# A transformer decoder's four passes over 64 sequences: each pass as one line of steps per engine instead of a loop between two blocks

### What does this kernel compute?

```python
def reference(x, ctx_1024, ...):
    ...
    x = _layernorm(x + _L0_attn_ref(x, L0_attn_Wq, L0_attn_Wk, L0_attn_Wv), axis=-1)
    x = _layernorm(x + _L0_xattn_ref(x, ctx_1024, ctx_1024, L0_xattn_wq, ...), axis=-1)
    x = _layernorm(x + _L0_ffn_ref(x, L0_ffn_w_gate, L0_ffn_w_up, L0_ffn_w_down), axis=-1)
    x = _layernorm(x + _L1_attn_ref(x, L1_attn_qkv_w, ...), axis=-1)
    x = _layernorm(x + _L1_xattn_ref(ctx_1024, x), axis=-1)
    x = _layernorm(x + _L1_ffn_ref(x, L1_ffn_Wq, ...), axis=-1)
    return x

def _L0_attn_ref(x, Wq, Wk, Wv):      # 16 heads of 16
    ...
    energy = jnp.einsum('nhqd,nhkd->nhqk', q, k)
    attn = jax.nn.softmax(energy / jnp.sqrt(jnp.float32(hd)), axis=3)
    out = jnp.einsum('nhql,nhld->nhqd', attn, v)
    return out.transpose(0, 2, 1, 3).reshape(N, S, D)
```

### What does the change do?

The three segments of a pass become one list of steps, `before + body * 15 + after`, which every engine walks once in one block. There is no hardware loop, no block border and no `prime` inside a pass, and a step's place in the list gives its bank, its group of probability tiles and all its waits as constants. The order of the steps within a turn is what it was. The time warping keeps its loops.

```diff
@@ -300,39 +300,35 @@
 class Counts:
 
 
-    def __init__(self, order, body):
-        self.index = {step: n for n, step in enumerate(order)}
-        self.at, self.per, self.bank, self.banks = {}, {x: 0 for x in SIGNALS}, {}, [0] * BANKS
-        for step in order:
+    def __init__(self, line):
+        self.line = line
+        self.at, self.total, self.bank, self.banks = {}, {x: 0 for x in SIGNALS}, {}, [0] * BANKS
+        self.turn, self.freed, self.core_before, self.group, self.freed_by = [], {}, {}, {}, {}
+        latest, seen_steps, in_bank, cores = {}, {}, [None] * BANKS, []
+        uses = 0
+        for n, step in enumerate(line):
+            self.turn.append(seen_steps.get(step, 0))
+            seen_steps[step] = self.turn[n] + 1
+            latest[step] = n
             seen = {}
             for x in signals(step):
-                self.per[x] += 1
-                self.at[x, step, seen.get(x, 0)] = self.at[x, step, -1] = self.per[x]
+                self.total[x] += 1
+                self.at[n, x, seen.get(x, 0)] = self.at[n, x, -1] = self.total[x]
                 seen[x] = seen.get(x, 0) + 1
-        in_bank = [[] for _ in range(BANKS)]
-        for n, (use, step) in enumerate([(use, step) for step in order for use in bank_uses(step)]):
-            b = n % BANKS
-            self.banks[b] += step[0] != "pv"
-            self.bank[use] = (b, self.banks[b])
-            in_bank[b].append(use)
-
-        cores = [step for step in order if step[0] == "core"]
-        self.core_before = {step: cores[n - 1] for n, step in enumerate(cores)}
-
-        self.group = {step: n % GROUPS for n, step in enumerate(step for step in body if step[0] == "core")}
-        self.freed_by = {}
-        for step in cores:
-            n, att = self.index[step], step[1]
-            for pv in (order[n - 1 - i] for i in range(len(order))):
-                if pv[0] == "pv" and self.group[step] in self.groups(pv):
-                    self.freed_by[step] = pv
-                    break
-        self.before = {use: turns[n - 1] for turns in in_bank for n, use in enumerate(turns)}
-
-    def groups(self, pv):
-        _, att, s, octet = pv
-        return {self.group["core", att, s, p] for p in range(core_steps(att)) if octet_of(att, p) == octet}
-
+            for use in bank_uses(step):
+                b = uses % BANKS
+                uses += 1
+                self.banks[b] += step[0] != "pv"
+                self.bank[n, use] = (b, self.banks[b])
+                self.freed[n, use] = in_bank[b]
+                in_bank[b] = (n, use)
+            if step[0] == "core":
+                self.group[n] = len(cores) % GROUPS
+                self.core_before[n] = cores[-1] if cores else None
+                if len(cores) >= GROUPS:
+                    _, att, s, p = line[cores[-GROUPS]]
+                    self.freed_by[n] = ("pv", att, s, octet_of(att, p))
+                cores.append(n)
 
 def build(nc, nb, io, out):
     stack = ExitStack()
@@ -530,10 +526,10 @@
                     self.lg, self.ex = each("lg", [P, QT, H + 1]), each("ex", [P, QT, H + 1])
                     self.top, self.gs = each("top", [P, QT, 8]), each("gs", [P, 16, QT])
 
-        def segment(phase, tiles, order, passes, ordinal, base, where, last):
-
-
-            counts = Counts(order, orders(phase)[1])
+        def segment(phase, tiles, line, base, where):
+
+
+            counts = Counts(line)
             att, w, row, split = PASSES[phase][0], tiles.w, tiles.row, tiles.split
             x0, x, vv, kb, qb, mp, outT = tiles.x0, tiles.x, tiles.vv, tiles.kb, tiles.qb, tiles.mp, tiles.outT
             rc, at, res, stats, mv = tiles.rc, tiles.at, tiles.res, tiles.stats, tiles.mv
@@ -558,71 +554,58 @@
 
 
 
-                def __init__(self, eng, it):
-                    self.eng, self.it, self.step, self.seen = eng, it, None, {}
-
-                def wait(self, name, step, nth=-1, behind=0):
-
-
-
-                    if step not in counts.index:
-                        return
-                    k = counts.at[name, step, nth] - behind
-                    if counts.index[step] <= counts.index[self.step]:
-                        k += counts.per[name]
-                    elif passes == 1:
-                        return
-                    self.eng.wait_ge(sems[name], self.it * counts.per[name] + (base[name] + k))
+                def __init__(self, eng):
+                    self.eng, self.n, self.step, self.turn, self.latest, self.seen = eng, None, None, None, {}, {}
+
+                def move(self, n):
+                    self.n, self.step, self.turn, self.seen = n, line[n], counts.turn[n], {}
+                    self.latest[line[n]] = n
+
+                def wait(self, name, step, nth=-1):
+
+                    if step in self.latest:
+                        self.eng.wait_ge(sems[name], base[name] + counts.at[self.latest[step], name, nth])
 
                 def tell(self, ins, name, step):
-                    n = self.seen.get((name, step), 0)
-                    assert (name, step, n) in counts.at, (name, step, n)
-                    self.seen[name, step] = n + 1
-                    self.seen[name] = self.seen.get(name, 0) + 1
-                    assert self.seen[name] == counts.at[name, step, n], (name, step)
+                    n = self.seen.get(name, 0)
+                    assert step == self.step and (self.n, name, n) in counts.at, (name, step, n)
+                    self.seen[name] = n + 1
                     ins.then_inc(sems[name], 1)
 
                 def link(self, ins, name):
 
-                    step = self.step
-                    n = self.seen.get((name, step), 0)
-                    self.tell(ins, name, step)
-                    self.wait(name, step, nth=n)
+                    n = self.seen.get(name, 0)
+                    self.tell(ins, name, self.step)
+                    self.wait(name, self.step, nth=n)
 
                 def bank(self, use):
-                    return pj[counts.bank[use][0]]
+                    step = use[:-1] if use[0] in ("gu", "max") else use
+                    return pj[counts.bank[self.latest[step], use][0]]
 
                 def wait_bank_full(self, use):
-                    b, k = counts.bank[use]
-                    self.eng.wait_ge(bank_full[b], self.it * counts.banks[b] + (base["bank"][b] + k))
+                    b, k = counts.bank[self.n, use]
+                    self.eng.wait_ge(bank_full[b], base["bank"][b] + k)
 
                 def wait_bank_free(self, use):
 
-                    before = counts.before[use]
-                    if before != use:
-                        name, step, nth = emptied_by(before)
+                    before = counts.freed[self.n, use]
+                    if before is not None:
+                        name, step, nth = emptied_by(before[1])
                         self.wait(name, step, nth)
 
                 def filled(self, ins, use):
-                    ins.then_inc(bank_full[counts.bank[use][0]], 1)
-
-                def stored(self, semaphore, step):
-
-                    self.eng.wait_ge(semaphore, ordinal(step, self.it) * 16 + 16)
+                    ins.then_inc(bank_full[counts.bank[self.n, use][0]], 1)
+
+                def stored(self, semaphore):
+
+                    if self.turn > 0:
+                        self.eng.wait_ge(semaphore, 16 * self.turn)
 
             def walk(eng, do):
-
-                if passes > 1:
-                    with eng.Fori(0, passes) as it:
-                        ck = Clock(eng, it)
-                        for step in order:
-                            ck.step = step
-                            do(ck, step)
-                else:
-                    ck = Clock(eng, 0)
-                    for step in order:
-                        ck.step = step
-                        do(ck, step)
+                ck = Clock(eng)
+                for n, step in enumerate(line):
+                    ck.move(n)
+                    do(ck, step)
 
             def alone(eng):
 
@@ -649,7 +632,7 @@
 
                 def do(ck, step):
                     kind, what, s = step[:3]
-                    b = ordinal(step, ck.it) * STREAMS[phase] + s
+                    b = ck.turn * STREAMS[phase] + s
                     if kind == "load":
                         tokens = x0[s][:].rearrange("p a b -> p (a b)")
                         if phase == "A":
@@ -685,11 +668,10 @@
                                          tokens_stored[phase][s], 16)
 
                 walk(sp, lambda ck, step: do(ck, step) if step[0] in ("load", "fetch", "store") else None)
-                if last:
-                    for s in range(STREAMS[phase]):
-                        sp.wait_ge(tokens_stored[phase][s], 16 * (nb // STREAMS[phase] + 1))
-                        if phase == "C":
-                            sp.wait_ge(dist_stored[s], 16 * (nb // STREAMS[phase] + 1))
```

(73 more changed lines are left out.)

### Where does the old version spend its time?

How to read it: one execution, slowest core, us unless ns; L and a number is a source line. 1 busy time by engine, 2 the same in 40 slices (tenths; PEclk the granted TensorE clock), 3 DMA queues, 4 the chain that set the end, 5 groups by cost and what they waited for, 6 DMA issues and landing times. The chain is left out here.

```text
span 7510.7 us, 165770 instructions
## 1 busy us (share of the span) xinstructions
PE 5981.4 (80%) x54804; PEld 3981.5 (53%) x54914; DVE 5466.5 (73%) x12626; ACT 3799.6 (51%) x6883; POOL 2613.5 (35%) x2600
## 2 busy tenths in 40 slices
PE   6888888677778787776888888888218888888887
PEld 4555555444445454453665665665105566556555
DVE  5766666568888888886667667667657777777776
ACT  4666666444545454453555555555104545545454
POOL 0111111112222222222433433433315555655554
PEclk9999999888888888887999999999658999999998
DMA  1111111100000000000000000000100000000000
GB/s 52 35 39 39 39 39 35 39 13 24 19 22 21 18 22 19 23 17 23 29 26 23 29 26 23 29 26 21 35 16 23 17 26 25 19 25 19 25 26 11
DMA packets 140401, 194.58 MB, mean 26 GB/s; under 512 B 25808, under 2 KB 63696, under 8 KB 139344
## 3 DMA queue, kind: packets, MB, share of 16 engines
q1 hardware_dynamic: 139728, 185.26, 7.9%
HBM read 113.03 MB, written 72.18 MB: 25 GB/s over the span
## 5 line engine op out<-in xcount | busy, mean ns | idle before, releaser
L1097 DVE TENSOR_REDUCE Amp<-pj 128x2 f32<-128x512 f32 x1024 | 645.2, 685 | 270.7 <-PE pj L812 270.3
L1097 DVE TENSOR_REDUCE Cmp<-pj 128x2 f32<-128x512 f32 x1024 | 642.7, 685 | 166.8 <-PE pj L812 164.9
L1097 DVE TENSOR_REDUCE Dmp<-pj 128x2 f32<-128x512 f32 x1024 | 647.5, 685 | 157.8 <-PE pj L812 154.6
L950 ACT ACTIVATE Cpr<-st 128x512 f32<-128x512 f32 x1024 | 529.4, 607 | 371.4 <-PE st L747 371.4
L950 ACT ACTIVATE Dpr<-st 128x512 f32<-128x512 f32 x1024 | 528.2, 604 | 366.1 <-PE st L747 366.1
L950 ACT ACTIVATE Apr<-st 128x512 f32<-128x512 f32 x1024 | 528.6, 603 | 354.9 <-PE st L747 354.8
L1032 POOL TENSOR_SCALAR Bve<-Bmv 128x2 f32<-128x2 f32 x128 | 29.4, 230 | 1416.5 <-DVE Bmv L1163 1416.5
L747 PE MATMUL st<-Aq,Ak 32*128 32x256 f32 x4096 | 371.3, 412 | 97.9 <-issue 78.4
L1032 POOL TENSOR_SCALAR Ave<-Amv 128x2 f32<-128x2 f32 x64 | 14.7, 229 | 1224.9 <-DVE Amv L1163 1224.9
L1008 POOL TENSOR_TENSOR Dnrm<-Dnrm,power 128x32 f32<-128x32 f32 x64 | 348.7, 5448 | 214.0 <-DVE Dnrm L1075 214.0
L747 PE MATMUL st<-Dq,Dk 32*128 32x256 f32 x4096 | 362.9, 432 | 36.5 <-DVE Dq L1104 31.7
(11 more groups left out here) (310 smaller groups left out, 16065.8 us busy)
## 6 DMA issues: line engine op xcount, KB each, us to landing
Ax0T<-in_xT SPq DMA_DIRECT2D x64, 256.0 KB, 2.6
Ax<-in_x SPq DMA_DIRECT2D x64, 256.0 KB, 3.0
x_A_scratch<-Ax SPq DMA_DIRECT2D x64, 256.0 KB, 2.0
Bx<-x_A_scratch SPq DMA_DIRECT2D x64, 256.0 KB, 2.7
x_B_scratch<-Bx SPq DMA_DIRECT2D x64, 256.0 KB, 2.0
Cx<-x_B_scratch SPq DMA_DIRECT2D x64, 256.0 KB, 2.8
x_C_scratch<-Cx SPq DMA_DIRECT2D x64, 256.0 KB, 2.0
Dx<-x_C_scratch SPq DMA_DIRECT2D x64, 256.0 KB
```

What stands on the lines that cost most here:

```text
L950: ck.tell(act.activation(dst, st[bank][0:n, :], ACT.Exp, scale=HD ** -0.5), "probs_ready", step)
L1097: ins = dve.tensor_reduce(dst, src, AX.X, ALU.max, negate=True)
```

### How long did it take before?

| | before |
|---|---|
| median of 3 runs | 7495.62 us (7490.02 to 7511.54) |
| the profiled execution: time, span | 7512.51 us, 7510.7 us |
| PE busy | 5981.4 us (80%), 54804 matmuls |
| DVE busy | 5466.5 us (73%) |
| ACT busy | 3799.6 us (51%) |
| POOL busy | 2613.5 us (35%) |
| instructions in all | 165770 |
| instruction fetch (queues q8 and q14) | 9.31 MB |
| mean granted TensorE clock | 0.898 |

### Faster or slower?

Change in run time: -5.0%.

| | before | after |
|---|---|---|
| median | 7500.46 us (4 runs, 7490.02 to 7511.54) | 7128.18 us (4 runs, 7118.76 to 7131.26) |
| span of the profiled execution | 7510.7 us | 7129.5 us |
| instructions in all | 165770 | 143478 |
| instruction fetch, queue q8 | 7.60 MB | 7.41 MB |
| mean granted TensorE clock | 0.898 | 0.917 |

The ratio is 0.9501, with a 95% interval of 0.9484 to 0.9519: 372 us less by the medians, 381 us by the profiled spans.

A forecast was written before the change was run, and what follows sets the result against it. It took TensorE's stream to bound A, C and D, and VectorE most of B; 406 us from jumps plus 50 us from borders made 7496 - 456 = 7040 us, range 6870 to 7270 us.

The forecast's parts named there:

- TensorE's idle time at each return to the loop's top is the loop's cost, and it goes.: Passes' loops: TensorE's waits for nothing, together 166 us, go with the jumps; 14 x 29 = 406 us saved over four passes.
- The slow clock: TensorE after each jump back: it leaves the hole at a granted clock near 0.5, which goes with the jumps.
- In pass A the hole costs 12 us a turn.: Pass A, each jump: window has 28 matmuls instead of 112, a loss of 7.5 us; with neighbours estimated at 12 us.
- In pass B the hole costs little, 4 us, since VectorE is busy beside it.: Pass B, each jump: VectorE is busy for 9.17 of 10 us while TensorE falters, so 4 us a turn.
- The constants save nothing, since the normal window is full.: Waits in all passes: constants in place of register values were left at a saving of nothing.
- Borders and semaphore blocks give back 50 us.: Block borders and primes: TensorE waited 23.2 us before line 875; all eight borders estimated at 50 us.
- A straight line might pay for fetching all along, 518 us.: Rival, all 64 turns: three more 2.7 us stalls each, about 7560 us; slower by over 0.3% had chance 0.06.

### Why was the prediction right?

**The main cause.** The loop's jumps stalled the engines: of the 381 us by which the straight line is shorter, about 230 to 240 were theirs. Up to 97 us more were waits whose values the loop had to work out in registers. (A turn is one round of the four sequences in flight; a pass has 16, and its loop of 15 jumps back 14 times.) In each of the 14 jumps of a pass TensorE stood idle for nothing that the profile shows, 5.6 us in pass A (78.4 us in 28 waits), 6.0 in C (84.7 us in 14) and 2.9 in D (40.9 us in 14), and VectorE 3.9 us in B (54.1 us in 14). One such jump in the timeline of TensorE, kernel before, with nothing but matmuls of the same step on either side:

```profile
936.37 1.09 PE L835 MATMUL pj<-ident,AoutT 128*128 128x128 f32 x8 [0.25 <-ACT AoutT L955]
940.64 1.50 PE L747 MATMUL st<-Aq,Ak 32*128 32x256 f32 x6 [3.18 <-issue]
944.64 1.64 PE L747 MATMUL st<-Aq,Ak 32*128 32x256 f32 x9 [2.51 <-issue]
```

Six matmuls after the first stall there is a second, within one run of equal matmuls, and the profile shows nothing that they wait for. With the loop, its borders and its register waits all kept, and only a prefetch hint for the closing branch added (300 instructions more in all, one per iteration and engine), the kernel took 7312.32 us, 173 us less than the kernel before on the same chip, and in A all of these stalls were gone; the bytes on the main instruction queue fell from 7.60 to 3.01 MB. A hint that moves no data and changes no wait did this, so the stall is the fetching of the code at the loop's top. The Trainium skill, "Runtime: NRT & Kernel Launch", section "Instruction fetch mechanics", says that a taken branch whose target lies outside the pages held forces a fetch before execution goes on; the trace agrees, with 2.9 to 6.0 us a jump on TensorE. The section "Control Flow Timing" of "Advanced Engine Details and Errata" in the Trainium skill gives about 108 ns for a compare-and-branch; what was measured here, whole microseconds, holds the fetch too.

**How the 381 us of the profiled spans divide**, with turns 23.2 us shorter in sum:

| part | how it is known | us |
|---|---|---|
| jumps | difference of the turns less what registers alone put back: (5.5 - 0.2) + (7.6 - 0.7) + (6.7 - 2.6) = 16.3, and 0 in B, x 14 | about 230, or 240 with the hint's bound for D |
| register values in the waits | straight line with them put back: 0.2 + 3.4 + 0.7 + 2.6 = 6.9, x 14, at 1.4 times the instructions | up to 97 |
| eight block borders | straight line with them put back, spans | 24 |
| the rest: raising of semaphores, entries of loops | not tried alone | about 30 |

The row of the registers is too high in D. The loop with the hint keeps its register waits and takes 110.93 us a turn there, 1.7 above the straight line's 109.24, so registers are at most 1.7 of D's 6.7 us and the jump at least 5.0; that puts the jumps at 17.2 x 14 = 241 us and the registers at 84.

As a cross-check, a kernel with 3 jumps a pass and register waits in 12 of 15 turns took 7200.45 us. By this table it should be 7128 + 3/14 x 230 + 12/15 x 97 = 7255 us, by the jumps alone 7177; it lies between. Two things fit that: three jumps in A cost next to nothing, and it runs about 17,300 register instructions where the run from which the 97 us come has 33,700. The split between jumps and registers is known to some 50 us, no better.

**Step by step.**

- *TensorE's idle time at each return to the loop's top is the loop's cost, and it goes.* Right for A, C and D. A turn of C gained 7.6 us (forecast 7) and one of D 6.7 (forecast 6), though up to 1.7 us of D's came from the waits and not from the jump. The slow clock went in part: TensorE was busy for 150 us less with the same matmuls.
- *In pass A the hole costs 12 us a turn.* This is the term that was most mis-sized: it was 5.5 us, which makes 91 us over 14 turns, more than the whole error of 84 us between 456 forecast and 372 measured. I had put the whole hole down to the jump, by counting matmuls in the window of the slow clock and its neighbours. But a wait for the next sequence's inputs lay in the same hole. With the jump gone that wait came out: TensorE waits for the inputs 97.4 us in 36 waits, before 65.5 in 26, and its clock falls behind it. The timeline of TensorE in the kernel after:

```profile
970.92 3.06 PEld L688 LDWEIGHTS pj<-Ax0T,A_wq 128*128 128x128 f32 x8 [4.10 <-DMA Ax<-in_x]
970.92 3.78 PE L688 MATMUL pj<-Ax0T,A_wq 128*128 128x256 f32 x8 [3.82 <-DMA Ax<-in_x]
```

  These eight matmuls take 3.78 us, where the same eight take 1.99 us in a full stretch: the engine had been idle and the granted clock of the window is 0.66. The load is issued at 967.64 us, 3.3 us before, behind the step that frees its buffer. With pass A's later loads left out, a turn of A fell to 73.8 us in the straight line and to 81.9 in the loop: the lead of the line is 8.1 us when nothing else fills the hole, and 5.5 when the wait does.
- *In pass B the hole costs little, 4 us, since VectorE is busy beside it.* The number was near (3.4 us) and the reason wrong. With the jumps' stalls a third shorter, B's turn stayed at 119.47 us; with no jump in the turns but register values in the waits, it was 119.47 us again; with constants it is 116.05. What B gained came from the constants, all or nearly all of it: that run has 252 register instructions a turn on VectorE against the loop's 207, so as an estimate from their ratio up to 0.6 of the 3.4 us could still be the jump's. B is the pass in which VectorE is busiest (87% against TensorE's 81% after the change), and of the loop's register instructions VectorE ran 207 a turn there, against 71 in A.
- *The constants save nothing, since the normal window is full.* Wrong. The window that I looked at was one of pass A, where TensorE is the limit and VectorE has slack, and there it holds (0.2 us a turn). In B and D the waits by a register lengthen the gap between some dependent VectorE operations and not others: by 0.08 us at a pair of the MLP, 16 times a turn of B, from 0.20 to 0.37 at one pair in D, by nothing where a reciprocal's result is taken up. That the number came so near is in part luck. The forecast put 406 us on the jumps and nothing on the constants; the turns gave back 325, of which the jumps are 230 to 240. The missed term, 84 to 97 us, made up for about half of what the jumps fell short.
- *Borders and semaphore blocks give back 50 us.* The sum was right, 56 us lie outside the turns; the borders alone are 24 by the spans.
- *A straight line might pay for fetching all along, 518 us.* It doesn't: 7.60 MB were fetched on the main instruction queue with the loop and 7.41 MB without, so the loop saved no fetching; and no wait for nothing on TensorE within the passes is over 1.8 us in the straight line. Such waits before the score matmuls sum to 45.0 us, 30.4 of them in pass B, where VectorE is the busier engine; whether they cost anything was not tried.

### What carries over to other kernels?

If an engine stands idle with nothing to wait for, as often as a loop jumps back, suspect the jump, and test it with a hint on the branch; if the straight line would fetch no more than the loop does, as here, it can be written out. Price a hole by what would be left in it: look in the same hole for a wait with another releaser (here a load, issued 3.3 us before its use) and count only the difference. Judge small costs on each wait in the stage whose busiest engine issues them, not in the one where the window is full for another engine.

### What was unexpected of the hardware?

- A hint for the closing branch, one instruction a turn, took away all of the stall in pass A (5.6 us a jump), in D all (2.9 a jump) but one wait of 5.5 us, nearly half of it in C (6.0 to 3.2 us) and a third in B (3.9 to 2.5 us). Why it is not complete in C and B was not tried.
- A wait for a value worked out just ahead of it lengthened some of VectorE's steps between dependent operations, from 0.72 to 0.80 us and from 0.20 to 0.37 from start to start, and left others as they were; the pass in which VectorE is busiest paid 3.4 us a turn for such waits.
- The jump's stall on VectorE in B, 3.9 us a turn, cost nothing that could be measured beside the registers: 119.45 us a turn with both, 119.47 with registers alone (and a fifth more of them on VectorE).
